# Transposes moved from the DMA queues to TensorE in a layer with windowed attention between two gated adapter steps

## The edit

K and Q are computed with the weights as the stationary operand and the transposed norm as the moving one, 64 matmuls of 128 columns for a unit instead of 16 of 512, so that they come out transposed. The rotary step works on the transposed form, with tables that are loaded tile by tile, and writes straight to where the DMA transpose wrote before. The norms of all tiles, the probabilities of all heads and the attention outputs are transposed by TensorE; probabilities and outputs go, as bf16, into the score regions, from which ScalarE (in B1 VectorE for odd heads) copies them to SBUF. A score region is now free when that copy is done. Stage A's PSUM banks for K and V go from six in turn to four. Q units 2 and 3 of a tile are computed a half tile later than before, and `O_STEPS` moves the points at which the output projection is interrupted.

```diff
-    return 2 * f - 1 if f else 0
-def tu(f):
-    return 2 * f + 2 if f < G - 1 else 2 * G - 1
+    return 2 * f if f in (0, G) else 2 * f - 1
+def tu(R, f):
+    return 2 * f + 1 if f in (G - 1, R.NT - 1) else 2 * f + 2
...
-    return r % 3 if r < 4 * G else r % 6
+    return r % 3 if r < 4 * G else (0, 1, 2, 5)[r % 4]
...
+def p_by_dve(R, n):
+    return n < 8 * R.NQ and n % 2 == 1
+def p_evicted(e, K, R, n):
+    d = len([m for m in range(n + 1) if p_by_dve(R, m)])
+    if n + 1 > d:
+        e.wait_ge(K.S.p_eva, n + 1 - d)
+    if d:
+        e.wait_ge(K.S.p_evd, d)
 def o_left(e, K, quad):
-    e.wait_ge(K.o_t[quad % 3], 16 * (quad // 3 + 1))
+    e.wait_ge(K.S.ot_ev, quad + 1)
...
+def pe_unit_free(e, K, R, r, t):
+    S = K.S
+    e.wait_ge(S.x_ev, 4 * tu(R, t) + 4)
+    if 3 <= r < 4 * G + 2:
+        e.wait_ge(S.kv_ev, r - 2 if r < 4 * G else r - 1)
+    elif r >= 4 * G + 2:
+        e.wait_ge(S.kv_ev, r - 3)
 def pe_k(e, K, R, t, qd):
+    r = k_unit(R, t, qd)
     if t == 0:
         e.wait_ge(K.ld_wk[qd], 64)
-    pe_unit(e, K, k_unit(R, t, qd), t, qd, K.w1, 0, NCH)
+    pe_unit_free(e, K, R, r, t)
+    for n in range(4 * NCH):
+        hh, c = divmod(n, NCH)
+        i = e.matmul(K.bank(kv_bank(r), hh * 128, hh * 128 + 128),
+                     K.w(K.w1, qd, c)[:, hh * 128:hh * 128 + 128],
+                     K.unT[t % G][:, c * 128:(c + 1) * 128], start=(c == 0), stop=(c == NCH - 1))
+    i.then_inc(K.S.kv_mm, 1)
...
+    for half in range(2):
+        pe_tx(e, K, G, half)
     for qd in range(4):
         f = G + qd // 2
         for t in range(G):
@@ -682,6 +627,12 @@
             pe_k(e, K, R, t, qd)
...
+            if qd == 1 and t in (0, 1):
+                pe_tx(e, K, G + 1, t)
+            if qd == 3 and t in (1, 2):
+                pe_tu(e, K, R, G, t - 1)
+            if qd == 3 and t in (3, 4):
+                pe_tx(e, K, G + 2, t - 3)
     for t in range(G, R.NT):
         f = t + 2
         if f < R.NT:
@@ -689,8 +640,14 @@
         pe_k(e, K, R, t, 0)
         if f < R.NT:
             pe_c_a(e, K, f)
+        if t + 1 < R.NT:
+            pe_tu(e, K, R, t + 1, 0)
         for qd in range(1, 4):
             pe_k(e, K, R, t, qd)
+            if qd == 1 and t + 1 < R.NT:
+                pe_tu(e, K, R, t + 1, 1)
+            if qd >= 2 and f + 1 < R.NT:
+                pe_tx(e, K, f + 1, qd - 2)
             if f < R.NT:
                 pe_ya(e, K, f, qd - 1)
...
+def q_order(R, i, k):
+    if k < 2:
+        return 4 * i - 2 + k if i else k
+    return 4 * i + k + 2 if i < R.NQ - 1 else 4 * i + k
...
+    for n in range(c0, c1):
+        hh, c = divmod(n, NCH)
+        m = e.matmul(K.bank(5 + g % 2, hh * 128, hh * 128 + 128),
+                     K.w(K.w1, k, c)[:, hh * 128:hh * 128 + 128],
+                     K.unTB[i % 3][:, c * 128:(c + 1) * 128], start=(c == 0), stop=(c == NCH - 1))
+    if c1 == 4 * NCH:
         m.then_inc(S.q_mm, 1)
...
+def beside_p(K, R, j, n):
+    c0 = 512 if j < R.NQ - 1 else 0
+    return region(K, n + 1)[:, c0:1024]
...
-        e.wait_ge(S.a_exp, n - 1)
+        p_evicted(e, K, R, n - 2)
...
-        p_landed(e, K, R, n)
-        if full:
-            e.wait_ge(S.pm, 2 * (masked(R, a) + h + 1))
+        p_evicted(e, K, R, n)
         out = K.bank(7, (h % 4) * 128, (h % 4) * 128 + 128)
         pT = K.pT[n % PTB]
         for b in range(len(kv)):
+            if full and b == len(kv) - 1:
+                e.wait_ge(S.pm, 2 * (masked(R, a) + h + 1))
...
 def pe_p(e, K, R, n):
     S = K.S
-    if n not in tp_slots(R):
+    if not 0 <= n < 16 * R.NQ:
         return
-    k, nb = n - tp_slots(R)[0], len(tile_of(R, n // 8)[2])
-    p, _, _ = p_slot(K, R, n)
-    if k == 0:
-        e.wait_ge(S.q_ev, 4 * R.NQ)
     e.wait_ge(S.a_exp, n + 1)
-    if k >= 1:
-        e.wait_ge(S.p_ev5, k)
-    for b in range(min(nb, 4)):
-        m = e.matmul(K.bank(5, b * 128, b * 128 + 128), p[:, b * 128:(b + 1) * 128], K.id_sb[:],
-                     start=True, stop=True)
-    m.then_inc(S.p_mm5, 1)
-    if nb > 4:
-        if tp_wide(R, k):
-            e.wait_ge(S.p_ev6, tp_wide(R, k))
-        for b in range(4, nb):
-            m = e.matmul(K.bank(6, b * 128 - 512, b * 128 - 384), p[:, b * 128:(b + 1) * 128],
-                         K.id_sb[:], start=True, stop=True)
-        m.then_inc(S.p_mm6, 1)
+    out, p = region(K, n)[:, 0:512].bitcast(BF16), K.p[n % 3]
+    for b in range(len(tile_of(R, n // 8)[2])):
+        m = e.transpose(out[:, b * 128:(b + 1) * 128], p[:, b * 128:(b + 1) * 128], K.id_sb[:])
+    m.then_inc(S.p_mm, 1)
+def pe_ot(e, K, R, quad, n):
+    S = K.S
+    if quad < 0:
+        return
+    e.wait_ge(S.av_ev, quad + 1)
+    region_free(e, K, R, n)
+    out, o = region(K, n + 1)[:, 512:1024].bitcast(BF16), K.o_sb[quad % 3]
+    for b in range(4):
+        m = e.transpose(out[:, b * 128:(b + 1) * 128], o[:, b * 128:(b + 1) * 128], K.id_sb[:])
+    m.then_inc(S.ot_mm, 1)
 def pe_phase_b1(e, K, R):
@@ -844,17 +823,22 @@
     nu = 8 * R.NT
     e.wait_ge(S.kv_ev, nu)
     e.wait_ge(S.y_add, 4 * R.NT)
-    for k in range(4):
-        pe_q(e, K, 0, k, 0, 16)
+    for k in range(2):
+        pe_q(e, K, R, 0, k, 0, 64)
     for a in range(R.NQ):
         q = a + 1 < R.NQ
         for h in range(8):
             pe_scores(e, K, R, a, h)
-            pe_p(e, K, R, 8 * a + h - 2)
-            if q and h % 2 == 0:
-                pe_q(e, K, a + 1, h // 2, 0, 10)
-            if q and h % 2 == 1:
-                pe_q(e, K, a + 1, h // 2, 10, 16)
+            c0, c1, c2 = ((0, 16, 36), (36, 48, 64))[h % 2]
+            if q:
+                pe_q(e, K, R, a + 1 - h // 4, h // 2, c0, c1)
+            pe_p(e, K, R, 8 * a + h - 1)
+            if h in (3, 5):
+                pe_ot(e, K, R, 2 * a - 2 + h // 5, 8 * a + h)
+            if q:
+                pe_q(e, K, R, a + 1 - h // 4, h // 2, c1, c2)
+            if not q and h < 2:
+                pe_q(e, K, R, a, h + 2, 0, 64)
...
+O_STEPS = ((0, 6, 13), (13, 14, 16), (0, 4, 9), (9, 12, 16), (0, 4, 9), (9, 12, 16))
...
+            if h == 6 and o1:
+                pe_o(e, K, R, i - 1, 0, 0, 4)
+            if h == 7 and o1:
+                pe_o(e, K, R, i - 1, 0, 10, 13)
+            pe_p(e, K, R, n - 1)
+            if h in (3, 5) and i <= R.NQ:
+                pe_ot(e, K, R, 2 * a - 2 + h // 5, n)
...
-def dve_rope(e, K, r, t, src):
-    S = K.S
-    off = t * 64
-    csl, ssl = K.c2_sb[:, off:off + 64], K.s2_sb[:, off:off + 64]
-    cbc = AP(csl.tensor, csl.offset, [list(csl.ap[0]), [0, 4], [0, 2], [1, 64]])
-    sbc = AP(ssl.tensor, ssl.offset, [list(ssl.ap[0]), [0, 4], [0, 2], [1, 64]])
-    rot = AP(src.tensor, src.offset + 64, [list(src.ap[0]), [128, 4], [-64, 2], [1, 64]])
-    x4 = lambda v: v.rearrange("p (h x j) -> p h x j", h=4, x=2)
-    half = lambda v, x: AP(v.tensor, v.offset + 64 * x, [list(v.ap[0]), [128, 4], [1, 64]])
+def dve_rope(e, K, r, src, table, out):
+    S = K.S
     ta, tb = K.rt_a[r % 2], K.rt_b[r % 2]
-    e.tensor_tensor(x4(ta), x4(src), cbc, ALU.mult).then_inc(S.rope_t, 1)
-    e.tensor_tensor(x4(tb), rot, sbc, ALU.mult).then_inc(S.rope_t, 1)
-    e.wait_ge(S.rope_t, 3 * r + 2)
-    e.tensor_tensor(half(src, 0), half(ta, 0), half(tb, 0), ALU.add).then_inc(S.rope_t, 1)
-    e.tensor_tensor(half(src, 1), half(ta, 1), half(tb, 1), ALU.subtract).then_inc(S.rope, 1)
+    h4 = lambda v: v.rearrange("p (h t) -> p h t", h=4)
+    def heads(lo, hi, c0):
+        a = table[lo:hi, c0:c0 + 128]
+        return AP(a.tensor, a.offset, [list(a.ap[0]), [0, 4], [1, 128]])
+    e.tensor_tensor(h4(ta), h4(src), heads(0, 128, 0), ALU.mult).then_inc(S.rope_t, 1)
+    e.tensor_tensor(h4(tb[0:64, :]), h4(src[64:128, :]), heads(64, 128, 128),
+                    ALU.mult).then_inc(S.rope_t, 1)
+    e.tensor_tensor(h4(tb[64:128, :]), h4(src[0:64, :]), heads(0, 64, 128),
+                    ALU.mult).then_inc(S.rope_t, 1)
+    e.wait_ge(S.rope_t, 3 * r + 3)
+    e.tensor_tensor(out, ta, tb, ALU.add).then_inc(S.rope, 1)
...
-    if n not in tp_slots(R) or not two_banks(R, n):
+    if n < 0 or not p_by_dve(R, n):
         return
-    w = 128 * (len(tile_of(R, n // 8)[2]) - 4)
+    w = 128 * len(tile_of(R, n // 8)[2])
     pT = p_place(e, K, R, n)
-    e.wait_ge(S.p_mm6, tp_wide(R, n - tp_slots(R)[0] + 1))
-    e.tensor_copy(pT[:, 512:512 + w], K.bank(6, 0, w)).then_inc(S.p_ev6, 1)
+    e.wait_ge(S.p_mm, n + 1)
+    e.tensor_copy(pT[:, 0:w], region(K, n)[:, 0:512].bitcast(BF16)[:, 0:w]).then_inc(S.p_evd, 1)
...
-def act_tx(e, K, f):
+def act_tx(e, K, f, *halves):
     if f >= 1:
         e.wait_ge(K.S.g_mm, f)
-    for half in range(2):
+    for half in halves or range(2):
         act_t(e, K, tx(f), half, K.xnT)
+def act_tu(e, K, R, f, half):
+    if f >= G and f - G >= R.OFF:
+        un_stored(e, K, R, f - G)
+    act_t(e, K, tu(R, f), half, K.unT[f % G])
...
-    p_free(e, K, R, n)
-    e.activation(p[:, 0:w], K.ps[:, (n % 2) * 1024:(n % 2) * 1024 + w], AF.Exp,
+    if n >= 3:
```

(178 more changed lines are left out.)

295 lines of the change are left out of this document (91 added, 204 removed).

## The program it belongs to

```python
x = x + 0.5 * ffn(layernorm(x))      # 8 experts, top 2, rank 16
x = x + attention(layernorm(x))
x = x + 0.5 * ffn(layernorm(x))

def attention(u):
    q, k, v = split_heads(u @ wq), split_heads(u @ wk), split_heads(u @ wv)
    q, k = rotary(q), rotary(k)
    s = einsum('bhqd,bhkd->bhqk', q, k) * 128 ** -0.5
    s = where((k_pos > q_pos - 1024) & (k_pos <= q_pos), s, neg)
    return einsum('bhqk,bhkd->bhqd', softmax(s), v) @ wo

def ffn(u):
    p = softmax(u @ gate_w.T); w, sel = top_k(p, 2); w = w / sum(w)
    return einsum('ter,te,eor->to', einsum('td,erd->ter', u, lora_A), combine(w, sel), lora_B) * 2
```

## The kernel as it stood

| what | value |
|---|---|
| time, median of 3 runs (lowest to highest) | 1540.33 us (1529.54 to 1550.82) |
| the profiled execution: its time; span of its slowest core (core 4) | 1542.67 us; 1541.1 us |
| spans of even cores 0, 2, 4, 6 | 1540.3, 1536.9, 1541.1, 1525.7 us |
| spans of odd cores 1, 3, 5, 7 | 1497.1, 1490.1, 1498.0, 1496.5 us |
| mean granted TensorE clock, core 4 | 0.979 |
| busy, core 4: TensorE / VectorE / ScalarE / GpSimd | 1393.8 / 911.5 / 663.7 / 390.9 us |
| chain that ended last: TensorE / sync queue / DMA | 38% / 20% / 20% |
| DMA packets: all; under 512 B | 496,046; 421,424 |

### Profiler output for the unedited kernel

One profiled execution on the slowest core, in us unless ns is written; L12 is line 12 of the kernel. 1 busy time (PEld: TensorE's weight loads), 2 busy tenths in 40 slices (PEclk: granted clock), 3 DMA queues, 4 the chain that ended last, 5 costly groups with the idle time before them and its releaser, 6 DMA issues.

```text
span 1541.1 us, 31365 instructions; the slowest of 8 cores (1490.1 to 1541.1 us)
## 1 busy us (share of the span) xinstructions
PE 1393.8 (90%) x8916; PEld 728.5 (47%) x8916; DVE 911.5 (59%) x1871; ACT 663.7 (43%) x1437; POOL 390.9 (25%) x767
## 2 busy tenths in 40 slices
PE   4799999999999999989999899867989999999996
PEld 2444444444444444444555455443545555555553
DVE  6733655555446522545567677743566777777764
ACT  3421212221222133445555555563566565665642
POOL 6000002212222122111124444461111233433330
PEclk9999999999999999999999999977999999999998
DMA  9999779999989588588999999997899999999983
GB/s 206 208 198 206 149 168 155 186 154 173 173 178 193 147 249 306 130 157 166 180 188 195 187 192 186 198 238 183 153 195 202 199 198 196 205 194 207 192 174 109
DMA packets 496046, 287.92 MB, mean 187 GB/s; under 512 B 421424, under 2 KB 451120, under 8 KB 493568
## 3 DMA queue, kind: packets, MB, share of 16 engines
q1 hardware_dynamic: 443152, 175.04, 61.0%
q0 software_dynamic: 52720, 110.78, 31.8%
HBM read 155.34 MB, written 65.60 MB: 143 GB/s over the span
## 4 chain that ended last, share of the span: by engine, by line
PE 38%; SPq 20%; DMA 20%; issue 8%; DVE 7%; ACT 5%; POOL 1%; DVEq 0%; ACTq 0%; POOLq 0%
PE ps_all L612 23%; SPq L2001 19%; DMA work<-work 11%; PE ps_all L882 6%; DMA y<-work 4%; DMA xu<-x_ext 2%; PE ps_all L720 2%; PE ps_all L773 1%; PE ps_all L809 1%; DVE stat L1009 1%; PE ps_all L539 1%; DMA work<-xu 1%; ACT work L1548 1%; ACT work L1633 1%; DVE work L1121 1%
## 5 line engine op out<-in xcount | busy, mean ns | idle before, releaser
L612 PE MATMUL ps_all<-w,work 128*128 128x512 bf16 x2304 | 515.1, 381 | 4.6 <-ACT work L1439 4.6
L1238 DVE TENSOR_REDUCE nm<-ps_all 128x1 f32<-128x1024 f32 (+7 forms) x288 | 292.2, 1016 | 140.8 <-PE ps_all L784 123.0
L612 PEld LDWEIGHTS ps_all<-w,work 128*128 128x128 bf16 x2304 | 224.5, 98 | 275.1 <-issue 13.7
L1548 ACT ACTIVATE work<-ps_all,nm 128x1024 bf16<-128x1024 f32 (+7 forms) x226 | 216.3, 957 | 209.9 <-DVE nm L1238 189.4
L882 PE MATMUL ps_all<-w,work 128*128 128x512 bf16 x1152 | 284.6, 382 | 16.1 <-DVE work L1121 8.7
L720 PE MATMUL ps_all<-w,work 128*128 128x512 bf16 x1152 | 270.7, 379 | 1.3 <-ACT work L1431 1.3
L809 PE MATMUL ps_all<-w,work 128*128 128x128 bf16 x1856 | 137.4, 220 | 40.0 <-POOL work L1852 23.7
L882 PEld LDWEIGHTS ps_all<-w,work 128*128 128x128 bf16 x1152 | 106.7, 98 | 123.0 <-issue 25.0
L1009 DVE BATCH_NORM_STATS2 stat<-xu 128x6 f32<-128x512 f32 x192 | 128.6, 690 | 57.0 <-DMA xu<-x_ext 43.4
L720 PEld LDWEIGHTS ps_all<-w,work 128*128 128x128 bf16 x1152 | 106.7, 98 | 113.4 <-issue 2.1
L773 PE MATMUL ps_all<-w,work 128*128 128x512 bf16 (+3 forms) x520 | 139.2, 346 | 17.0 <-ACT work L1633 7.7
(11 more groups left out here) (106 smaller groups left out, 1414.5 us busy)
## 6 DMA issues: line engine op xcount, KB each, us to landing
tab<-x_ext SPq DMA_DIRECT2D x72, 256.0 KB, 5.0
y<-work POOLq DMA_DIRECT2D x64, 256.0 KB, 5.2
xu<-x_ext SPq DMA_DIRECT2D x15, 1024.0 KB, 7.5
xu<-wq SPq DMA_DIRECT2D x13, 1024.0 KB, 8.9
work<-unT_s SPq DMA_DIRECT2D x18, 512.0 KB, 5.6
w<-kT_s POOLq DMA_DIRECT2D x36, 256.0 KB, 5.0
w<-v_s POOLq DMA_DIRECT2D x36, 256.0 KB, 4.3
w<-wv POOLq DMA_DIRECT2D x16, 512.0 KB, 51.5
```

Source lines behind the costliest of these rows:

```text
L612: i = e.matmul(K.bank(kv_bank(r)), K.unT[t % G][:, c * 128:(c + 1) * 128], K.w(w, qd, c), start=(c == 0), stop=(c == NCH - 1))
L1238: e.reduce_max(K.nm[:, n % 4:n % 4 + 1], reg[:, 0:128 * len(kv)], axis=AX, negate=True).then_inc(S.a_max, 1)
L1548: e.activation(p[:, 0:w], K.ps[:, (n % 2) * 1024:(n % 2) * 1024 + w], AF.Exp, bias=K.nm[:, n % 4:n % 4 + 1], accum_out=K.sums[:, n % 16:n ...
```

## Timing with the edit

New time over old: 1.0915, so slower.

The changed kernel takes 1681.5 us against 1540.33 before: ratio 1.0915, 95% interval 1.0736 to 1.1094. It is slower by 141 us, and above the range that was given. On the profiled execution the even cores end at 1674.0 to 1679.9 us and the odd ones at 1669.9 to 1672.4, so the odd cores, which ended 43 us earlier before (1498.0 against 1541.1), now end 8 us earlier.

The account below looks back on a forecast made before the run. Core 4, the slowest, was taken as bound by TensorE; 138 us of new transposes less some 10, 26 and 62 us coming back gave +13, +30 and -3, together +40: 1580 us, range 1530 to 1635.

Parts of the forecast that it names:

- 138 us of new work: TensorE, three stretches: transposes of probabilities, norms and outputs at 55.6 ns each add 23, 56 and 59 us, 138 in all.
- idle and slow-clock time: TensorE: of 109 us idle and some 20 us of slow clock, some 10, 26 and 62 us come back by stretch.
- waits removed would pay for much of the new work: Three stretches: 138 us of new TensorE work, less returning idle and slow-clock time, nets +13, +30 and -3 us.
- K and Q as narrow matmuls: Projections: 64 matmuls of 128 columns take 3.56 us, as 16 wide ones do, so the change should be free.
- small waits: Last stretch: score regions free later and ScalarE near its limit, so small waits stay; 62 us still come back.
- about 120: Last stretch: copies at 0.96 us each add about 120 us to ScalarE, busy 295 of 500 us before.
- 10 us of idle time back in stage A: Projections: some 10 us come back against 23 us of added transposes, net +13 us.
- the terms for the transposes themselves: TensorE: 1,776 blocks of probabilities, 416 of norms and 288 of outputs at 55.6 ns, 138 us in all.
- the gain of idle time: First half of the heads: some 26 us come back against 56 us of added transposes, net +30 us.
- The slow-clock time of B2: Last stretch: granted clock of 0.96, worth some 20 us, counted in the idle and slow-clock time there.

## Looking back

### Why the prediction of 1580 us, slower, missed the 1681 us

(A is the stage of norms, K and V; B1 that of Q and heads 0 to 7; B2 that of heads 8 to 15 and the output projection.) The main cause of the 141 us is that TensorE, which holds 79% of the chain that ended last in the changed kernel, got 158 us more of busy time (1552.0 against 1393.8 us on the slowest core of each) and only 19 us less of idle time (128 against 147). The forecast had 138 us of new work and 98 us of idle and slow-clock time coming back. Of the 101 us that it lacked, some 20 are work, of which the narrow matmuls make 18 by their starts, and some 79 idle and slow-clock time that did not come back: 63 of them in B2 (62 forecast, none found), 13 in A (10 forecast, 3 lost) and 3 in B1 (26 forecast, 23 found).

Experiments say what stands behind this. They split the 141 into four parts:

- **The probabilities' transposes as work, +30 us.** In the kernel before, leaving out their DMA transposes won 62 us (1481), and 1776 idle matmuls in TensorE's stream beside that brought 92 back (1573). Here the forecast's step, that waits removed would pay for much of the new work, was right: 99 us of work cost 30 net.
- **K and Q as narrow matmuls, +33 us.** The forecast had them free. This step failed: it compared 64 x 55.6 ns, read from starts, with 16 x 223.6 ns, a busy time divided by a count, which charges to a unit the end of its last matmul that overlaps the next. By starts a wide matmul takes 215.8 ns and a unit 3.45 us against 3.58, 18 us in 144 units. The Trainium skill, page "TensorE: Matmul & The Clock Gate", section "Wait — 56ns, not 53.3ns?", gives 55.6 and 215.7 ns from start to start of back-to-back matmuls of 128 and 512 columns at the full clock, with a fixed cost of some 2.5 ns for each; the trace agrees with 55.9 and 215.8. With narrow matmuls put alone into the kernel before, it took 33 us more (ratio 1.0232, 1.0187 to 1.0276). 15 of these are not explained by issue; some 6 go with longer waits for masks and DMA transposes in B1, which the changed kernel does not have, and the rest stays open. So of the 33 us only the 18 are shown for the changed kernel.
- **The loop through a score region, +49 us.** The forecast knew of it (the part of PSUM that holds a head's scores is free only after exponent, transposes and copy, ScalarE near its limit) but gave it "small waits" and let 62 us of idle and slow-clock time come back in B2. This step failed most: B2 grew by 58 us, all of its added busy time, and kept its idle time (70 to 71 us). With only the probabilities' DMA transposes left out and no work added, B2 fell by 33 us and its idle time from 70 to 45; with the idle matmuls beside that, its idle time was 42. The changed kernel lost these gains again. ScalarE took on 117 us in B2, as forecast (about 120), but reached 426 of 605 us and was not full: in 1130 to 1640 us it waited 111 us itself for TensorE's transposes. What counted was the order: TensorE stands at a head's transposes until its exponent is done, and at the next scores until a region is copied. With the copies cut to 128 columns the changed kernel took 33 us less, with the third norm behind the exponent 13 less, with both 49 less (1633), all at the same TensorE work.
- **Norms, outputs and the rest, about +29 us.** That is the remainder, 141 - 30 - 33 - 49, and was not run by itself; if narrow matmuls cost the changed kernel only 18 us, it is 44. Their 704 transposes are 704 x 56 ns = 39 us of TensorE. The forecast wanted 10 us of idle time back in stage A; there idle time went from 46 to 49 us and the stage grew by 35, for 23 us of norm transposes (416 x 56 ns) and 9 of narrow K. The remainder also holds the other rotary step, its tables, the four PSUM banks for K and V and the moved Q units, none of them run alone; in the trace after, TensorE waits in stage A for no copy out of a K or V bank.

So the terms for the transposes themselves were right (2480 x 56 ns = 139 us against the forecast 138), and the gain of idle time held for B1 (26 forecast, 23 found). The slow-clock time of B2, worth some 20 us to the forecast, was misread: it lies at the change from B1 to B2, where TensorE idles for over a quarter of the time. Before (core 4) and after (core 0), the change has much the same clock, and the steady part behind it has 1.00 in both:

```profile
994.50:1060.00 65.50, 38.36 (x338) 24.88 (x337) 27.33 (x56) 33.97 (x101) 27.22 (x56) 0.74 0.96 234
```

```profile
1075.00:1130.00 55.00, 39.56 (x328) 26.70 (x325) 21.44 (x45) 33.02 (x96) 19.33 (x39) 0.75 0.53 177
```

(the columns are the stretch and its length, busy us of TensorE, weight loads, VectorE, ScalarE and GpSimd, TensorE's clock, DMA share, GB/s; before, then after). Its short bursts between waits of up to 2.0 us for copies run in part at 1.2 GHz: eight transposes there take 0.80 us from start to start (1080.47 - 1079.67), against 0.45 in stage A.

```profile
1078.91 0.59 PE L752 MATMUL ps_all<-w,work 128*128 128x512 bf16 x3 [2.02 <-DVE work L1261]
...
1079.67 1.01 PE L804 MATMUL ps_all<-id_sb,work 128*128 128x128 bf16 x8
1080.47 0.63 PE L817 MATMUL ps_all<-id_sb,work 128*128 128x128 bf16 x4
```

What was argued and not shown: the four parts come from different kernels and were added; that they fit the whole is by the remainder, which takes up what they share. The 49 us are what two mendings of the loop gave back, and the loop may cost more.

### What to carry to other kernels

Where one engine is busy for some 90% of the time, count its idle time once. Removed waits and added work draw on the same idle time: leaving out the probabilities' DMA transposes won 62 us without the added work and 12 or less with it, and the added work cost 42 us with those waits in place and 92 of its 99 once they were gone. Ask of every helper that is taken off a side queue and put into an in-order stream what now stands in line behind it; here 49 of 141 us were copies and a norm on other engines, which the changed order put between TensorE and its next instruction. Take the cost of an instruction from starts in the timeline, for each width, and not from busy time over count.

### What the runs showed of the hardware

VectorE copies transposed bf16 probabilities out of PSUM faster than ScalarE: 128 x 1024 took 0.68 us (line L1261) against 1.02 us (L1589) in the timeline after:

```profile
853.96 1.02 ACT L1589 ACTIVATE work<-ps_all 128x1024 bf16<-128x1024 bf16 x1 [1.25 <-PE ps_all L804]
...
857.89 0.68 DVE L1261 COPY work<-ps_all 128x1024 bf16<-128x1024 bf16 x1
```

And a high DMA share by itself did not tell what DMA cost. Without 456 + 54 DMA transposes on a core it fell from 91% to 95% of each stage to 61%, 25% and 35% while the time rose by 141 us; with those of the probabilities alone left out it fell in B1 and B2 to 57% and 52%, and the time fell by 62.
